# Ten transfers of V by blocks, issued in two halves with a semaphore each

### What does this kernel compute?

```python
def attn_layer(x, Wqkv, qs, ksc, Wo):             # 16 heads of 64, INNER = 1024
    q, k, v = jnp.split(x @ Wqkv, 3, -1)          # then split by head
    q, k = l2norm(q) * qs, l2norm(k) * ksc
    q = q * cos * scale + rotate_half(q) * sin * scale
    k = k * cos * inv + rotate_half(k) * sin * inv
    out = local_attention(q, k, v)                # blocks of 32 queries see their own
    return out @ Wo                               # and the previous 32 keys, within a window of 32

def ffn_layer(x, g, bln, W1, b1, W2, b2):
    a, gate = jnp.split((layernorm(x) * g + bln) @ W1 + b1, 2, -1)
    return a * gelu(gate) @ W2 + b2

def ffn_ref(x):
    for i in range(6):
        x = attn_layer(shift_tokens(x), ...) + x
        x = ffn_layer(shift_tokens(x), ...) + x
    return x

x = x + 0.5 * ffn_ref(layernorm(x))
x = x + window_attention(layernorm(x))            # 16 heads of 8
x = x + 0.5 * ffn_ref(layernorm(x))
```

### What was edited?

The transfers of the two halves of V have a semaphore each. The five of the first half wait only for that half's evacuation and are issued ahead of the wait for the second half's. `evac_v` waits for the semaphore of its own half, `times_v` for both. The transfers, their sizes and their order are the same. Two small semaphores of `add_half_of_columns`, which runs once after each stack, are now made once and counted on from the first call to the second.

```diff
-        v_moved = sem("v_moved")
-        V_MOVES, FFN_LOADS = 10 * 16, 4 * 16
+        v_moved = [sem(f"v_moved_{half}") for half in range(2)]
+        V_MOVES, FFN_LOADS = 5 * 16, 4 * 16
...
-            def move_v(i):
+            def move_v(i, half):
                 if not plan.whole(i):
                     return
                 s = i % 2
-                sp.wait_ge(v_evac, plan.of_key_half(i, 1))
+                sp.wait_ge(v_evac, plan.of_key_half(i, half))
                 if i >= 2:
                     wait(sp, o_done, len(PARTS) * plan.wholes[i - 1])
-                for h in range(2):
-                    now, before, into = v_tok[:, s, h, :], v_tok[:, 1 - s, h, :], v_win[64 * h:64 * h + 64, s, :, h, :]
-                    own = 0 if s == 0 else WINDOW
-                    sp.dma_start(into[own:own + WINDOW, 0, :], now[0:WINDOW, :]).then_inc(v_moved, 16)
-                    sp.dma_start(into[WINDOW - own:2 * WINDOW - own, 0, :], before[P - WINDOW:P, :]).then_inc(v_moved, 16)
-                    for b in range(1, BLOCKS):
-                        sp.dma_start(into[:, b, :], now[WINDOW * (b - 1):WINDOW * (b + 1), :]).then_inc(v_moved, 16)
+                now, before, into = v_tok[:, s, half, :], v_tok[:, 1 - s, half, :], v_win[64 * half:64 * half + 64, s, :, half, :]
+                own = 0 if s == 0 else WINDOW
+                sp.dma_start(into[own:own + WINDOW, 0, :], now[0:WINDOW, :]).then_inc(v_moved[half], 16)
+                sp.dma_start(into[WINDOW - own:2 * WINDOW - own, 0, :], before[P - WINDOW:P, :]).then_inc(v_moved[half], 16)
+                for b in range(1, BLOCKS):
+                    sp.dma_start(into[:, b, :], now[WINDOW * (b - 1):WINDOW * (b + 1), :]).then_inc(v_moved[half], 16)
...
             for i in range(plan.count):
-                move_v(i)
+                move_v(i, 0)
+                move_v(i, 1)
...
                 if part == 0:
-                    pe.wait_ge(v_moved, V_MOVES * plan.wholes[i + 1])
+                    for moved in v_moved:
+                        pe.wait_ge(moved, V_MOVES * plan.wholes[i + 1])
...
                 act.wait_ge(v_full, plan.of_key_half(i, half))
-                wait(act, v_moved, V_MOVES * plan.wholes[i])
+                wait(act, v_moved[half], V_MOVES * plan.wholes[i])
```

More of the change, by code:

```diff
@@ L252, in layernorm_to_columns, with add_half_of_columns @@
             block.gpsimd(gpsimd)
-def add_half_of_columns(nc, base, xT, ident, psum, name, first):
+def add_half_of_columns(nc, base, xT, ident, psum, half_turned, half_added, before, first):
     with ExitStack() as ctx:
-        sem = lambda n: ctx.enter_context(nc.semaphore(f"{name}_{n}"))
-        turned, added = sem("turned"), sem("added")
         block = ctx.enter_context(nc.Block())
@@ L267, in _ @@
                 nc.tensor.transpose(psum[:, k, 0:P], xT[:, c:c + P], ident[:])
-                nc.tensor.transpose(psum[:, k, P:2 * P], xT[:, c + 1:c + 1 + P], ident[:]).then_inc(turned, 1)
+                nc.tensor.transpose(psum[:, k, P:2 * P], xT[:, c + 1:c + 1 + P], ident[:]).then_inc(half_turned, 1)
         @block.vector
@@ L272, in _ @@
             for k, t in enumerate(tiles):
-                dve.wait_ge(turned, k + 1)
+                dve.wait_ge(half_turned, before + k + 1)
                 row = base[:, t, :].rearrange("p (s d) -> p s d", s=2)
                 halves = psum[:, k, 0:3 * P].rearrange("p (s d) -> p s d", s=2)[:, :, 0:64]
-                dve.scalar_tensor_tensor(row, halves, 0.5, row, ALU.mult, ALU.add).then_inc(added, 1)
+                dve.scalar_tensor_tensor(row, halves, 0.5, row, ALU.mult, ALU.add).then_inc(half_added, 1)
 class Plan:
@@ L1402, in macaron @@
         psum = ctx.enter_context(nc.psum_tensor("psum", [P, 8, 512], FP32))
-        x_arrived, tables_arrived, others_arrived, stored, cleared = (
-            ctx.enter_context(nc.semaphore(n)) for n in ("x_arrived", "tables_arrived", "others_arrived", "stored", "cleared"))
+        x_arrived, tables_arrived, others_arrived, stored, cleared, half_turned, half_added = (
+            ctx.enter_context(nc.semaphore(n)) for n in ("x_arrived", "tables_arrived", "others_arrived", "stored", "cleared", "half_turned", "half_added"))
         OTHERS = [n for n in const if n not in ("ident", "tables")]
@@ L1433, in macaron @@
         stack(nc, dram, const, base, xT, psum, "f1", Plan("first"), load_constants, constants_loaded)
-        add_half_of_columns(nc, base, xT, const["ident"], psum, "r1", TILES - LAYER_TILES["attention"][0])
+        add_half_of_columns(nc, base, xT, const["ident"], psum, half_turned, half_added, 0, TILES - LAYER_TILES["attention"][0])
         layernorm_to_columns(nc, base, xT, const["ident"], psum, "ln2", TILES - LAYER_TILES["attention"][0])
@@ L1437, in macaron @@
         stack(nc, dram, const, base, xT, psum, "f2", Plan("second"))
-        add_half_of_columns(nc, base, xT, const["ident"], psum, "r2", TILES - OUT_TILES)
+        add_half_of_columns(nc, base, xT, const["ident"], psum, half_turned, half_added, LAYER_TILES["attention"][0], TILES - OUT_TILES)
         with ExitStack() as store:
```

### What does the profiler show before the change?

One profiled execution on the slowest core, in us unless ns is written; L12 is line 12 of the kernel. 1 busy time (PEld: TensorE's weight loads), 2 busy tenths in 40 slices (PEclk: granted clock), 3 DMA queues, 4 the chain that ended last, 5 costly groups with the idle time before them and its releaser, 6 DMA issues. The chain is left out here.

```text
span 1140.7 us, 29544 instructions; the slowest of 8 cores (1131.2 to 1140.7 us)
## 1 busy us (share of the span) xinstructions
PE 959.9 (84%) x10507; PEld 663.6 (58%) x10554; DVE 786.3 (69%) x1649; ACT 693.8 (61%) x1307; POOL 798.9 (70%) x1720
## 2 busy tenths in 40 slices
PE   1799989899998988699988586488989998899886
PEld 0366666666666665466666465256666666566664
DVE  6477877777777766577776435667777776777763
ACT  1366667666766666566666364256766666666763
POOL 4887787777877777787776032687777776877870
PEclk9899999999999999999999888699999999999998
DMA  4711232314223233121212001511233424333220
GB/s 123 214 39 43 74 99 65 88 39 137 76 53 95 66 106 107 39 76 44 72 39 70 7 2 62 162 48 40 64 111 86 126 77 121 90 99 79 74 60 25
DMA packets 59912, 88.28 MB, mean 77 GB/s; under 512 B 10876, under 2 KB 30584, under 8 KB 58232
## 3 DMA queue, kind: packets, MB, share of 16 engines
q1 hardware_dynamic: 59768, 86.39, 27.6%
HBM read 36.10 MB, written 0.20 MB: 32 GB/s over the span
## 5 line engine op out<-in xcount | busy, mean ns | idle before, releaser
L559 PE MATMUL psum<-f_w_qkv,xT 128*128 128x512 f32 x580 | 314.5, 629 | 8.5 <-DVE f_crossed L869 3.5
L1061 POOL TENSOR_TENSOR f_qk<-f_straight,f_rnorm 128x512 f32<-128x512 f32 x192 | 196.5, 1045 | 0.2
L768 ACT ACTIVATE f_squares<-psum 128x512 f32<-128x512 f32 x98 | 58.6, 598 | 147.6 <-PE psum L559 147.6
L867 DVE TENSOR_TENSOR f_straight<-psum,f_turn_tables 128x512 f32<-128x512 f32 x192 | 130.5, 680 | 18.8 <-ACT f_squares L768 13.9
L1049 POOL TENSOR_TENSOR f_straight<-f_straight,f_crossed 128x512 f32<-128x512 f32 x98 | 124.8, 1273 | 15.0 <-DVE f_crossed L869 14.5
L869 DVE TENSOR_TENSOR f_crossed<-psum,f_turn_tables 128x512 f32<-128x512 f32 x192 | 130.4, 679 | 0.0
L793 ACT ACTIVATE f_kT<-psum 64x512 f32<-64x512 f32 x196 | 115.5, 589 | 20.5 <-PE psum L627 17.5
L1043 POOL TENSOR_TENSOR f_straight<-f_straight,f_crossed 128x512 f32<-128x512 f32 x94 | 119.3, 1269 | 1.2 <-DVE f_crossed L869 1.1
L776 ACT ACTIVATE f_v_tok<-psum 128x512 f32<-128x512 f32 x98 | 59.0, 602 | 92.1 <-DMA f_v_win<-f_v_tok 88.7
L636 PE MATMUL psum<-ident,f_probs 128*128 128x128 f32 x376 | 61.3, 286 | 62.0 <-DVE f_hidden L983 59.9
L559 PEld LDWEIGHTS psum<-f_w_qkv,xT 128*128 128x128 f32 x580 | 91.8, 197 | 34.7 <-issue 21.9
(11 more groups left out here) (136 smaller groups left out, 1988.8 us busy)
## 6 DMA issues: line engine op xcount, KB each, us to landing
f_v_win<-f_v_tok SPq DMA_DIRECT2D x282, 130.0 KB, 2.4
f_w_qkv<-in_Wqkv SPq DMA_DIRECT2D x12, 1024.0 KB, 6.4
f_v_win<-f_v_tok SPq DMA_DIRECT2D x188, 65.0 KB, 2.0
f_w_qkv<-in_Wqkv SPq DMA_DIRECT2D x12, 512.0 KB, 7.2
f_w_o<-in_Wo SPq DMA_DIRECT2D x12, 512.0 KB, 5.3
f_w<-in_W SPq DMA_DIRECT2D x12, 341.0 KB
f_qk_scales<-in_qk_scales SPq DMA_DIRECT2D x12, 128.0 KB, 3.9
f_w<-in_W SPq DMA_DIRECT2D x12, 128.0 KB
```

The source lines that it names most:

```text
L559: nc.tensor.matmul(psum[:, "qkv".index(what), :], xT[:, column(t):column(t) + P], w_qkv[:, l % 2, at:at + 512], start=True, stop=True).the ...
L867: dve.tensor_tensor(by_head(straight[:, c, :]), by_head(bank), cos.unsqueeze(1).broadcast_to([P, 8, DHEAD]), ALU.mult)
L1061: return pool.tensor_tensor(by_head(qk[:, c, :]), by_head(straight[:, c, :]), spread(rnorm[:, at:at + 8], [P, 8, DHEAD]), ALU.mult)
```

### How fast was the old version?

| what | before |
|---|---|
| median of 3 runs | 1184.78 us (1144.39 to 1189.2) |
| profiled execution, its own time | 1142.58 us |
| its span, slowest core | 1140.7 us (cores 1131.2 to 1140.7) |
| TensorE busy | 959.9 us (84%) |
| VectorE busy | 786.3 us (69%) |
| ScalarE busy | 693.8 us (61%) |
| GpSimd busy | 798.9 us (70%) |
| mean granted TensorE clock, by core | 0.956 to 0.969 |
| transfers `v_win` from `v_tok` | 470 of them, 2.0 and 2.4 us from issue to landing (medians) |

### What did the forecast say?

TensorE, busy 959.9 of 1140.7 us, was examined for its largest idle time inside the stacks, 59.9 us before the probabilities' transposes; 0.93 us times 44, 41 us, off 1142.6 us leaves 1102 us, with 1083 to 1136 us holding it 8 times in 10.

### What happened to the run time?

Run time went down by 5.6%.

The kernel became faster: 1082.87 us at the median (four runs; the fastest 1080.52 us), and against the kernel before the ratio is 0.9441, 95% interval 0.9382 to 0.9501. The median of 1184.78 us in the table of before, and one of the four runs now (1181.61 us), come from runs in which the cores of one die were granted a lower clock, and the ratio leaves such runs out. The profiled executions, 1142.58 us before and 1080.52 us now, are the pair to compare.

A forecast was written before the change was run, and what follows sets the result against it.

The forecast's parts named there:

- this chain from ScalarE's wait to TensorE's: ScalarE's late evacuation of V's first half delays VectorE, then TensorE's probabilities' transposes; 88.7 us at ScalarE should vanish.
- a step like the one read: The profiled step where TensorE waits 0.77 us before the transposes and ScalarE 1.50 us before evacuating V's first half.
- the mean of the three, 0.93 us, times 44: TensorE's waits before the probabilities' transposes, 0.77, 1.27 and 0.76 us in three steps, averaged over 44 waits: 41 us gained.
- its 1083 us: Low end of the forecast range: the time if TensorE lost all 59.9 us of waiting before the probabilities' transposes.
- but no more than that: At the probabilities' transposes, TensorE's 0.77 us in the step shown goes entirely, and nothing beyond it.
- the half of the gain that the prediction held possible: Half or more of the gain might return as another wait in each step; a 20 us gain would give 1122 us.
- The rival in the prediction: VectorE, with 0.92 us idle before the transposes, may not move forward; 1122 us, within 2%, an outcome given 0.17.

### Why was the prediction right about the cause and too small in the sum?

**The main cause.** ScalarE could not evacuate V's first half until the transfers of the tile before had left the buffer, and it stood in that wait 88.7 us in 42 steps. Everything behind it in its list came late: the exponentials, the GELU, and so the bank that TensorE needs for the transposes of the probabilities, where TensorE stood 59.9 us. The change lets ScalarE's wait end before ScalarE comes to it. Four kernels pin it down. With only the waits separated the kernel took 1084.32 us, with only the transfers started earlier 1083.32 us, with the kernel before given only a third slot of that buffer 1090.05 us (1077.3 to 1079.8 us on the four cores that were granted a clock of 0.961 to 0.964), and with both semaphores but the needed transfers last in the queue 1145.21 us, against 1145.94 us for the kernel before on that chip. Each way of letting ScalarE's wait end in time brings the gain, and with the buffer freed as late as before there is none.

**What the prediction had right.** It named this chain from ScalarE's wait to TensorE's, said that ScalarE's 88.7 us would vanish (no wait for a transfer is left), that the first half's transfers would start some ten microseconds earlier (in one step at 307.70 us, where the second half's evacuation starts at 318.48 us), and that TensorE's wait at the transposes would go in a step like the one read (it is 1.1 us in all now). The direction, faster by over 2%, follows.

**The step that failed: the sum.** It forecast 1102 us, a gain of 41 us, from "the mean of the three, 0.93 us, times 44". The measured gain in the profiled executions is 62.1 us (1142.58 to 1080.52 us), and the median of 1082.87 us lies right at the low end of the range, 0.13 us under its 1083 us. Two things are missing from the 41 us, and a smaller one that is given back is not in it.

First, three steps stood for 44, though the total was known. The waits that they showed, 0.77, 1.27 and 0.76 us, are all below the mean; the 44 of the kernel before run from 0.27 to 2.97 us and sum to 59.9 us, 1.36 us each. All but 1.1 us of that went: 58.8 us, where 41 were forecast. There was no reason to keep a part back. The prediction also took 1.5 us as the least that ScalarE would gain in a step; its 42 waits run from 1.12 to 3.69 us, 2.1 us in the mean. The prediction argued in one step that the bank would be empty before TensorE came, by 308.4 us against 308.56 us, and the margin holds in long waits as well as in short ones: in 40 of 42 steps TensorE's wait was ScalarE's wait less 0.64 to 0.77 us, in 32 of them less 0.72 or 0.73 us. 1.50 us at ScalarE gave 0.77 us at TensorE, 2.00 gave 1.27, and 3.69 gave 2.97. A wait that is passed on with a constant discount is passed on whatever its length, and 42 times 0.72 us, 30 us, is about what the 88.7 us at ScalarE are more than TensorE's 59.9 us.

Second, the idle time in a row is less than what the wait cost. The prediction let the 0.77 us of its step go, "but no more than that", and more went, because the ends of matmuls are modelled. TensorE's rows of one step before, from the projection ahead of the wait to the products with V:

```profile
307.54 1.02 PE L559 MATMUL psum<-f_w_qkv,xT 128*128 128x512 f32 x2
309.33 0.66 PE L636 MATMUL psum<-ident,f_probs 128*128 128x128 f32 x4 [0.77 <-DVE f_hidden L983]
309.83 1.02 PE L559 MATMUL psum<-f_w_qkv,xT 128*128 128x512 f32 x2
310.69 0.83 PE L719 MATMUL psum<-f_hidden,f_w 128*128 128x128 f32 x6
311.49 0.63 PE L636 MATMUL psum<-ident,f_probs 128*128 128x128 f32 x4
312.05 0.32 PE L650 MATMUL psum<-f_v_win,f_pT 128*32 128x130 f32 x4
```

And after:

```profile
290.32 1.02 PE L558 MATMUL psum<-f_w_qkv,xT 128*128 128x512 f32 x2
291.19 0.60 PE L635 MATMUL psum<-ident,f_probs 128*128 128x128 f32 x4
291.62 1.02 PE L558 MATMUL psum<-f_w_qkv,xT 128*128 128x512 f32 x2
292.48 0.83 PE L719 MATMUL psum<-f_hidden,f_w 128*128 128x128 f32 x6
293.23 0.63 PE L635 MATMUL psum<-ident,f_probs 128*128 128x128 f32 x4
293.79 0.32 PE L650 MATMUL psum<-f_v_win,f_pT 128*32 128x130 f32 x4
```

The same stretch, start to start, takes 4.51 us before (307.54 to 312.05) and 3.47 us after (290.32 to 293.79), which is 1.04 us where the row says 0.77. A step whose row said 1.27 us took 5.01 us, 1.54 us more than 3.47. Both times 0.27 us is hidden: after the change the transposes start 0.87 us behind the projection, inside its modelled 1.02 us, and before it the pieces around the wait were stretched a little. An estimate from these two steps, 44 times 0.27 us, is 12 us.

Three steps hid far more, and there it was the clock. Behind waits of 2.66, 2.17 and 2.97 us the granted clock of TensorE fell to 0.50, which is 1.2 GHz, for about 3 us. The first of them, from its wait on, with the row of the view by windows from 209 to 210 us, whose last three numbers are the granted clock, the DMA engines' busy share and GB/s:

```profile
206.94 0.66 PE L636 MATMUL psum<-ident,f_probs 128*128 128x128 f32 x4 [2.66 <-DVE f_hidden L983]
...
208.71 1.49 PE L719 MATMUL psum<-f_hidden,f_w 128*128 128x128 f32 x6
...
209.00:210.00 1.00, 1.00 (x7) 1.00 (x7) 0.00 (x0) 0.93 (x2) 0.94 (x1) 0.50 0.00 0
```

The six FFN products took 1.49 us where they take 0.83 us otherwise, and the three stretches took 7.72, 7.31 and 8.21 us, 1.3 to 1.5 us more than the wait and the 0.27 us account for. In another step the clock stayed at 1.00 behind a wait of 2.18 us, so the length of the wait does not settle it. After the change 41 of the 47 such stretches take 3.46 to 3.47 us, none of them at the lower clock. All 47 stretches together took 240.3 us before and 165.7 us after, 74.6 us less. The idle rows are 58.8 us of that, so 15.8 us were hidden, some 4.2 us of them the clock's in those three steps.

Third, something is given back, though not the half of the gain that the prediction held possible. Where a tile lies at the start of a row of x, VectorE also multiplies by a mask (16 times on this core). That product took 0.29 us before. Now ScalarE and TensorE come to it sooner, and it runs beside a GpSimd operation. VectorE, GpSimd and TensorE before:

```profile
319.07 1.05 POOL L1061 TENSOR_TENSOR f_qk<-f_straight,f_rnorm 128x512 f32<-128x512 f32 x1
...
320.47 0.29 DVE L946 TENSOR_TENSOR f_x1T<-f_x1T,keep 64x128 f32<-64x128 f32 x1
...
320.90 0.30 PE L683 MATMUL psum<-ident,f_x1T 128*128 128x128 f32 x1 [0.24 <-DVE f_x1T L946]
```

And after:

```profile
300.80 2.04 POOL L1061 TENSOR_TENSOR f_qk<-f_straight,f_rnorm 128x512 f32<-128x512 f32 x2
...
302.20 0.79 DVE L946 TENSOR_TENSOR f_x1T<-f_x1T,keep 64x128 f32<-64x128 f32 x1
...
303.14 0.30 PE L683 MATMUL psum<-ident,f_x1T 128*128 128x128 f32 x1 [0.74 <-DVE f_x1T L946]
```

Before, the GpSimd operation had ended at 320.12 us when the product began at 320.47 us. After, it runs until 302.84 us and the product begins at 302.20 us and ends at 302.99 us, 0.15 us behind it. The median of the 16 is 0.79 us for 0.29 us, and TensorE's wait for them went from 4.1 to 11.6 us. The same kind of product after the FFN met a GpSimd operation in the kernel before too; its median went from 0.56 to 0.79 us, and TensorE's wait for it from 3.6 to 5.7 us. That is 9.6 us given back. The Trainium skill, "SBUF — State Buffer", section "SBUF: two separate sides", states that a VectorE operation with two SBUF inputs and a GpSimd operation that reads SBUF take a shared port pair in turn, each for its whole instruction; these rows agree, with 0.79 us against 0.29 us and the product's end 0.15 us behind GpSimd's. The collision was read from the traces and not tried by itself.

Together: 58.8 us of idle rows and 15.8 us hidden beside them, less 9.6 us, is 65.0 us, against 62.0 us of span. The 3.0 us between them are not traced.

**The rival in the prediction.** It held that VectorE, with only 0.92 us of idle time in the stretch, might not move forward, so that half of the gain came back. VectorE's wait for the gate was itself ScalarE's doing. It fell from 74.0 us in 49 times to 10.7 us in 8, and VectorE's list moved forward with ScalarE's.

**What was not needed.** The change starts the first half's transfers half a step earlier and also separates the waits. Either would have done: the five transfers behind the needed ones held the queue for about 3.2 us (321.34 to 324.49 us in the step read), and the mean wait was 2.1 us; even the longest, 3.7 us, was gone with either part alone. On separate semaphores, the Trainium skill, "DMA: Bandwidth & Descriptors", section "Why a DMA increments its semaphore by 16 and not by 1", states that two transfers in flight which share one semaphore can satisfy a wait before the first has fully landed, and asks for one semaphore per slot in flight. No run here shows that.

### What carries over to other kernels?

When a buffer's next writer waits, look at which transfers its wait counts and where those that read the buffer stand in their queue: here the wait counted ten issues of 0.54 to 0.62 us each, 3.2 us longer than the five that read the buffer needed. Separating the wait with the needed ones first in the queue, starting them earlier, or one more slot each removed the whole wait; separating it with the needed ones last removed nothing. To price such a wait, follow it to the engine that sets the time and take the total of all its waits there, not a mean of a few steps; a constant discount between the two engines' waits (here 0.72 us) points to the one causing the other, and the runs here bore it out. Then compare start to start of the same stretch with and without the wait, since modelled ends hide a part of it and the clock may fall behind a long one, and ask what the engines that come sooner will run into.

### What did the runs show of the hardware that was not expected?

A VectorE product of 64x128 elements from two tiles in SBUF took 0.29 us in the 15 cases in which GpSimd was idle beside it, and 0.79 us at the median (0.49 to 0.85 us) where GpSimd's 1.04 us products overlapped it. In the three other kernels that lost ScalarE's wait it became slower too (medians of 0.84, 0.85 and 0.84 us), while it stayed at 0.29 us in the one that kept the wait. The faster kernel thus made an operation on the path slower by bringing two engines' work together.

Behind three waits of TensorE, of 2.66, 2.17 and 2.97 us, its granted clock was 0.50 (1.2 GHz) for about 3 us, and the six FFN products, 0.83 us otherwise, took 1.48 to 1.49 us there. Behind a wait of 2.18 us in another step it was 1.00.
